# Routing the full-attention layer's experts by token: 18 dense (expert, block) units become 2 dense units and 9 pairs

## The edit

In the stage behind the full attention, tokens are sorted by their expert. A rank of each token is worked out on chip (prefix sums by matmul and scan, one-hot products for the inverse permutation). The normed tokens are stored to DRAM and fetched back in sorted order by indirect DMA on GpSimd's queue. The 1024 sorted rows form 2 blocks of 512, and a table of 9 pairs (block, expert) is worked out at run time. The weights of each pair are fetched by indirect DMA from a copy of all expert weights that is put together in DRAM earlier in the kernel, into a ring of 4 buffers. Each pair is one unit; its result is masked to the rows of its expert and added to Y. The finished rows are scattered to DRAM by indirect DMA, read back in token order and added to X. The residual MLP stays dense (2 units). The diff, cut to its core:

```diff
 
 
+class Sorted:
+
+
+
+
+    def __init__(self, layer, tiles, width):
+
+        self.layer, self.tiles, self.width = layer, tiles, width
+        self.choices = 1 if layer else 2
+        self.T = len(tiles)
+        self.rows = self.choices * self.T
+        self.sub = width // P
+        self.blocks = self.rows // self.sub
+        self.pairs = self.blocks + EXPERTS - 1
+        self.dense = len(quads(tiles)) if layer else 0
+
+        self.slot0 = 1 if layer else 0
+
+    def slot(self, p):
+        return (p + self.slot0) % W_RING
+
+
...
     with ExitStack() as ctx:
         q_dram = nc.dram_tensor("q_stack_dram", (HEADS, ROWS, SEQ), BF16, kind="Internal").ap()
         k_dram = nc.dram_tensor("k_stack_dram", (HEADS, ROWS, PADDED), BF16, kind="Internal").ap()
+        token_dram = nc.dram_tensor("token_dram", (NT * P, DIM), F32, kind="Internal").ap()
+        sorted_dram = nc.dram_tensor("sorted_dram", (2 * NT * P, DIM), F32, kind="Internal").ap()
+        expert_dram = nc.dram_tensor("expert_dram", (EXPERTS * P, 2 * FFN), F32, kind="Internal").ap()
 
...
 
-        W1 = [sb(f"W1_{k}", [P, FFN]) for k in range(2)]
-        W2 = [sb(f"W2_{k}", [P, FC, DIM]) for k in range(2)]
+        WR = sb("WR", [P, 2, 2 * FFN])
+        W1 = [WR[:, k, 0:FFN] for k in range(2)]
...
+        def pair_views(st):
+
+            n, e, b = st.pairs, EXPERTS, st.blocks
+            v = {}
...
+            v["passed"] = tab[:, 80:80 + n * (e - 1)].rearrange("p (n e) -> p n e", n=n)
+            v["expert"], v["block"] = tab[:, 192:192 + n], tab[:, 208:208 + n]
+            v["hot"] = tab[:, 224:224 + n * e].rearrange("p (n e) -> p n e", n=n)
+            v["low"], v["high"] = tab[:, 344:344 + n], tab[:, 360:360 + n]
+            v["row"] = tab[:, 376:376 + n * st.sub].rearrange("p (n s) -> p n s", n=n)
+            v["under"] = tab[:, 440:440 + n * st.sub].rearrange("p (n s) -> p n s", n=n)
...
+            def build_experts():
+
+                w1, w2 = d["L1_ffn_W1"], d["L1_ffn_W2"]
+                for e in range(EXPERTS):
+                    rows = expert_dram[e * P:(e + 1) * P, :]
+                    sp.dma_start(rows[:, 0:FFN], w1[e]).then_inc(experts_built, 16)
+                    sp.dma_start(rows[:, FFN:2 * FFN].rearrange("p (c o) -> p c o", c=FC),
+                                 w2[e].rearrange("(c p) o -> p c o", p=P)).then_inc(experts_built, 16)
+
+            def by_expert(st):
+
+                v = pair_views(st)
+                if st.dense:
+
+                    sp.wait_ge(w1_split[0], n.w[0])
+                    sp.dma_start(W1[0], d["L1_ffn_rW1"]).then_inc(w1_in[0], 16)
+
+                    sp.wait_ge(y_done, n.u + 2)
+                    sp.dma_start(W2[0], d["L1_ffn_rW2"].rearrange("(c p) o -> p c o", p=P)).then_inc(w2_in[0], 16)
+                    n.w[0] += 1
+                    n.w2[0] += 1
+                for quad in quads(st.tiles):
+                    n.xn += 1
+
+                    sp.wait_ge(xn_ready, n.xn)
+                    sp.dma_start(token_rows_of(quad), tiles_of(XN, quad)).then_inc(tokens_stored, 16)
+                n.rows_in_sum += 16 * st.rows
+
+                sp.wait_ge(row_out, n.rows_in_sum)
+                for q, quad in enumerate(quads(st.tiles)):
+                    for k in range(st.choices):
+                        at = k * st.T + quad[0]
+                        sp.dma_start(v["Y"][:, at * P:(at + len(quad)) * P].rearrange("p (t c) -> p t c", c=DIM),
+                                     sorted_dram[at * P:(at + len(quad)) * P, :].rearrange("(t p) c -> p t c", p=P))\
+                          .then_inc(row_in[q], 16)
+                for p in range(st.pairs):
+                    n.w[st.slot(p) % 2] += 1
+                n.u += st.dense + st.pairs
+
             experts(0, ALL, 0, 2)
             for dst, src in LOADS[VECTORS:]:
                 sp.dma_start(dst, src).then_inc(loaded, 16)
...
-                else:
-                    stacks(arg)
+                    n.xn += len(quads(ALL))
+                    if arg is ALL:
+                        build_experts()
+                    continue
+                stacks(arg)
+                n.xn += len(quads(arg.normed))
+                if arg is FULL:
+                    by_expert(BY_EXPERT)
+                elif kind == "l1":
                     experts(1, arg.out_tiles)
 
             sp.wait_ge(x_final, 1)
...
+            def by_expert(st):
+
+                v = pair_views(st)
+                n.xn += len(quads(st.tiles))
+
+                pool.wait_ge(xn_ready, n.xn)
+                pool.memset(v["Y"], 0.0).then_inc(y_zeroed, 1)
+                n.pairs += 1
+                m, h = st.rows, st.rows
+                which, tile = v["one_high"][:, :, 0, :], v["one_high"][:, :, 1, :]
+
+                pool.wait_ge(hot_ready, 2 * n.pairs - 1)
+                link(pool.tensor_scalar(which, tile, lane[:, 0:1], None, ALU.mult))
+                pool.tensor_tensor(tile, tile, upto128[:, 0:m].unsqueeze(2).broadcast_to([P, m, h]), ALU.mult)\
+                    .then_inc(one_high_ready, 1)
+
+                def weights(p):
+
+                    k = st.slot(p)
+                    pool.indirect_dma_start(ring[k], None, expert_dram, at_index(v["weights_at"][:, p:p + 1])).then_inc(ring_in[k], 16)
+
+                def tokens(b):
+
+                    for s in range(st.sub):
+                        at = b * st.sub + s
+                        pool.indirect_dma_start(v["tokens"][b % 2][:, s, :], None, token_dram[0:st.T * P, :],
+                                                at_index(v["from_row"][:, at:at + 1]))\
+                            .then_inc(token_in[b % 2], 16)
+
+                def spread_rows(b):
+
+                    for s in range(st.sub):
+                        at = b * st.sub + s
+                        pool.indirect_dma_start(sorted_dram, at_index(v["to_row"][:, at:at + 1]), v["Y"][:, at * P:(at + 1) * P], None)\
+                            .then_inc(row_out, 16)
+
+                pool.wait_ge(experts_built, 16 * 2 * EXPERTS)
+                pool.wait_ge(table_ready, n.pairs)
+                weights(0)
+                n.tokens[0] += len(quads(st.tiles))
+
+                pool.wait_ge(tokens_stored, 16 * n.tokens[0])
+                pool.wait_ge(ids_ready, n.pairs)
+                tokens(0)
+                weights(1)
+                tokens(1)
+                weights(2)
+                base = n.u + st.dense
+                if st.dense:
+
+                    pool.wait_ge(y_done, base + 2)
+                weights(3)
+                for p in range(st.pairs):
+                    if p + 2 < st.blocks:
+
+                        pool.wait_ge(x_split, n.xs + st.dense + p + 1)
+                        tokens(p + 2)
+                    if p + W_RING < st.pairs:
+
+                        pool.wait_ge(y_done, base + p + 3)
+                        weights(p + W_RING)
+                    b = p - (EXPERTS - 1)
+                    if b >= 0:
+
+                        pool.wait_ge(y_free, base + p + 3)
+                        spread_rows(b)
+                n.u = base + st.pairs
+                n.xs += st.dense + st.blocks
+
             for kind, arg in PLAN:
                 if kind == "moe":
                     n.xn += len(quads(ALL))
+                    n.u += len(quads(arg)) * EXPERTS
+                    n.xs += len(quads(arg))
...
+            def norm_gate(layer, seen, tiles, st=None):
 
                 bank = v_bank()
...
                 if not layer:
 
...
+            def places(st):
+
+                pe.wait_ge(picks_ready, n.picks + 1)
+                n.picks += 1
+                bank = v_bank()
+                half = st.rows * EXPERTS
+                counts = bank[:, half:2 * half].rearrange("p (e k t) -> p k e t", e=EXPERTS, k=st.choices)
+                for k, pick in enumerate((pick1b, pick2b)[:st.choices]):
+                    mine = tiles_of(pick, st.tiles)
+                    pe.matmul(bank[:, k * st.T * EXPERTS:(k + 1) * st.T * EXPERTS], not_before[:, :],
+                              mine.rearrange("p t e -> p (t e)"), start=True, stop=True, skip_group_check=True)
+                    ins = pe.matmul(counts[:, k], M("ones"), mine.rearrange("p t e -> p e t"),
+                                    start=True, stop=True, skip_group_check=True)
+                ins.then_inc(v_ready, 1)
+
+            def row_ids(st):
+
+                v = pair_views(st)
+                n.pairs += 1
+
+                pe.wait_ge(hot_ready, 2 * n.pairs)
+                pe.wait_ge(one_high_ready, n.pairs)
+                bank = v_bank()
+                for m in range(st.rows):
+                    ins = pe.matmul(bank[:, 0:2 * st.rows], v["one_low"][:, m, :], v["one_high"][:, m, :, :].rearrange("p s h -> p (s h)"),
+                                    start=(m == 0), stop=(m == st.rows - 1))
+                ins.then_inc(v_ready, 1)
+
```

(288 more changed lines are left out.)

88 lines of the change are left out of this document (78 added, 10 removed).

## The program it belongs to

```python
def _L1_ffn_ref(x, ...):
    ...
    x = x + ctx @ Wo + bo
    xn2 = _ln(x, ln2_g, ln2_b)
    xt = xn2.reshape(b * s, d)                      # d = 128
    probs = jax.nn.softmax(xt @ gate_w, axis=-1)    # 8 experts
    gate_val = jnp.max(probs, axis=-1, keepdims=True)
    expert_idx = jnp.argmax(probs, axis=-1)
    oh = jax.nn.one_hot(expert_idx, E, dtype=xt.dtype)
    xe = jnp.einsum('te,td->etd', oh, xt)
    he = jax.nn.gelu(jnp.einsum('etd,edf->etf', xe, W1) + b1[:, None, :], approximate=False)   # f = 512
    ye = jnp.einsum('etf,efd->etd', he, W2) + b2[:, None, :]
    moe_out = jnp.einsum('te,etd->td', oh, ye) * gate_val
    rm = jax.nn.gelu(xt @ rW1 + rb1, approximate=False) @ rW2 + rb2
    coef = jax.nn.softmax(xt @ coef_w + coef_b, axis=-1)
    ff = moe_out * coef[:, 0:1] + rm * coef[:, 1:2]
    return x + ff.reshape(b, s, d)
```

## Baseline

| | before |
|---|---|
| median of 3 runs (lowest to highest) | 1324.41 us (1324.04 to 1325.72) |
| span of the profiled execution, slowest core | 1325.2 us (cores: 1310.6 to 1325.2) |
| PE busy | 1135.2 us (86%) |
| PE weight loads busy | 773.1 us (58%) |
| DVE (VectorE) busy | 726.3 us (55%) |
| ACT (ScalarE) busy | 625.6 us (47%) |
| POOL (GpSimd) busy | 159.3 us (12%) |
| chain that ended last, by engine | PE 64%, DVE 21%, ACT 5%, SP queue 4%, DMA 3% |

### Its profile

One profiled execution on the slowest core, in us unless ns is written; L12 is line 12 of the kernel. 1 busy time (PEld: TensorE's weight loads), 2 busy tenths in 40 slices (PEclk: granted clock), 3 DMA queues, 4 the chain that ended last, 5 costly groups with the idle time before them and its releaser, 6 DMA issues.

```text
span 1325.2 us, 26549 instructions; the slowest of 8 cores (1310.6 to 1325.2 us)
## 1 busy us (share of the span) xinstructions
PE 1135.2 (86%) x11087; PEld 773.1 (58%) x11087; DVE 726.3 (55%) x1515; ACT 625.6 (47%) x861; POOL 159.3 (12%) x347
## 2 busy tenths in 40 slices
PE   4999999879799999979998489998799984964869
PEld 4999999634354445548996122222389972652348
DVE  5322222587787777736323788887333235634843
ACT  3434444446555555554443067777644431421663
POOL 4000000137541010020001100000000000101100
PEclk9999999878799999987999689999889997965889
DMA  5000000032121111001100311100011004203113
GB/s 148 17 17 24 17 15 3 3 39 29 22 27 25 20 25 27 3 25 27 46 25 9 37 20 20 17 11 2 25 40 43 30 9 136 67 3 86 41 43 107
DMA packets 46585, 44.01 MB, mean 33 GB/s; under 512 B 8865, under 2 KB 32514, under 8 KB 46466
## 3 DMA queue, kind: packets, MB, share of 16 engines
q1 hardware_dynamic: 44738, 38.98, 13.8%
q10 hardware_dynamic: 1728, 3.34, 0.8%
HBM read 26.04 MB, written 5.44 MB: 24 GB/s over the span
## 4 chain that ended last, share of the span: by engine, by line
PE 64%; DVE 21%; ACT 5%; SPq 4%; DMA 3%; issue 3%; POOL 0%; DVEq 0%; ACTq 0%
PE pO L1059 18%; PE banks L1046 15%; DVE negmax L1958 14%; PE pO L1261 7%; PE banks L1204 4%; PE banks L1226 4%; PE pO L1275 2%; SPq L596 2%; PE banks L1184 2%; DMA QS<-max_rows 2%; PE pO L958 2%; DVE XN L1662 1%; PE banks L987 1%; ACT PT_more L1557 1%; PE pO L1157 1%
## 5 line engine op out<-in xcount | busy, mean ns | idle before, releaser
L1958 DVE TENSOR_REDUCE negmax<-banks 128x2 f32<-128x1024 f32 (+4 forms) x384 | 396.9, 1065 | 119.4 <-PE banks L1204 65.2
L1482 ACT ACTIVATE hidden<-banks,bias 128x512 f32<-128x512 f32 (+1 forms) x300 | 190.2, 662 | 253.9 <-PE banks L1046 253.7
L1059 PEld LDWEIGHTS pO<-W,hidden 128*128 128x128 f32 x2256 | 263.4, 192 | 4.8
L1059 PE MATMUL pO<-W,hidden 128*128 128x128 f32 x2256 | 264.3, 275 | 0.0
L1802 DVE SCALAR_TENSOR_TENSOR X<-pO,coef,X 128x128 f32<-128x128 f32 x282 | 79.9, 345 | 319.8 <-PE pO L1059 319.8
L1046 PE MATMUL banks<-XS,W1S 128*128 128x512 f32 (+1 forms) x900 | 222.3, 398 | 2.7 <-ACT hidden L1482 1.8
L1557 ACT ACTIVATE XN<-banks 128x1024 f32<-128x1024 f32 x160 | 163.4, 1026 | 93.6 <-PE banks L1184 58.2
L1046 PEld LDWEIGHTS banks<-XS,W1S 128*128 128x128 f32 x900 | 164.8, 198 | 34.7 <-issue 5.0
L1204 PE MATMUL banks<-KS,QS 48*128 48x512 bf16 x704 | 135.5, 395 | 53.5 <-DVE negmax L1958 25.6
L1226 PE MATMUL banks<-QS,KS 51*128 51x512 bf16 (+3 forms) x768 | 122.6, 350 | 31.4 <-DVE negmax L1958 22.5
L1204 PEld LDWEIGHTS banks<-KS,QS 48*128 48x128 bf16 x704 | 33.8, 95 | 165.8 <-issue 104.0
(11 more groups left out here) (232 smaller groups left out, 1017.7 us busy)
## 6 DMA issues: line engine op xcount, KB each, us to landing
W<-in_L_ffn_W_dram SPq DMA_DIRECT2D x64, 256.0 KB, 2.9
k_stack_dram<-Kp ACTq DMA_DIRECT2D x12, 272.0 KB, 4.6
KS<-k_stack_dram SPq DMA_DIRECT2D x28, 102.0 KB
KS<-Kp SPq DMA_DIRECT2D x52, 51.0 KB
QS<-Qp SPq DMA_DIRECT2D x50, 48.0 KB
KS<-Kp SPq DMA_DIRECT2D x52, 34.0 KB
QS<-Qp SPq DMA_DIRECT2D x50, 32.0 KB
q_stack_dram<-Qp SPq DMA_DIRECT2D x6, 256.0 KB, 5.9
```

The source lines that it names most:

```text
L1059: ins = pe.matmul(y[:, r * P:(r + 1) * P], hidden[u % 2][:, c, r * P:(r + 1) * P], W2[k][:, c, :], start=(c == 0), stop=(c == FC - 1))
L1482: act.activation(hidden[u % 2][:, c, 0:w], pU[c][:, 0:w], ACT.Gelu, bias=bias1[k][:, c:c + 1]).then_inc(gelu_done, 1)
L1958: dve.tensor_reduce(dst, src, AX_X, ALU.max, negate=True).then_inc(a_free, 1)
```

## Timing with the edit

The kernel needs nearly the same time, 0.49% less.

The changed kernel takes 1318.77 us (median of 20 runs), the kernel before 1324.01 us beside it. The ratio is 0.9951, with a 95% interval of 0.9931 to 0.9970: some 6.5 us less (4 to 9 us by the interval; the two medians alone differ by 5.2 us). The profiled execution of the changed kernel took 1318.22 us with a span of 1316.4 us on its slowest core, core 3. A few runs, in which the cores of one die had a lower granted clock than the others and took longer, are in the medians but neither in the ratios nor in means over runs.

What follows compares the result with a forecast made beforehand. The prediction took TensorE as the limit where the change acts: -44.4 + 14 + 7 + 13 = -10 us, so 1314 us, with 1300 to 1335 in 8 of 10 cases.

Steps and rivals of the forecast that it cites:

- What is removed: Expert stage behind the full attention: 18 units become 2 + 9 = 11, removing 7 x 6.34 = 44.4 us from TensorE's path.
- The gap at the start: Start of the changed stage: row numbers, inverse permutation and token fetch idle TensorE 12 us, plus 2 us for lower clock.
- The pairs: Nine sorted units: register load, register addressing on TensorE and transposes add 0.8 us each, 7 us; the weight ring of four holds.
- The tail: Stage end, after the last addition: four scatters, read back and additions, nothing hiding them; 7.5 overlapped to 21.3 serial, taken as 13 us.
- Nothing outside the stage moves: Rest of the kernel: no cost entered the sum; copying weights in DRAM falls in the earlier expert stage and costs nothing.
- The rival on the slow side that the prediction named: GpSimd's indirect DMAs take over 4.6 us each: end 21, start 25, weight waits 13 us; +22, 1346 us; slower 0.24.

Runs made afterwards that it cites:

- both moves: Changed kernel with VectorE's bias and mask table behind the first tokens, and later pairs' weight fetches after the first token split: 1314.59 us, ratio 0.9928.

## Afterwards

### Why the prediction was right, and which of its steps missed

The prediction was 1314 us, 10 us less than before; measured were 1318.8 and 6.5 us less. Direction and range hold. That the number came so near is partly luck: a cost of 7 us that did not come stood against costs that were too small or left out.

- **What is removed** (right). Seven units at 6.34 us, 44.4 us, fully on the path. With six of the 18 units left out of the kernel before and nothing else, the kernel became 38.8 us faster, 6.5 us for each.
- **Main cause of the small gain.** TensorE runs out of work at both ends of the new stage. On the slowest core the front (up to the fourth up-projection) lost 17.8 us and the tail (from the last down-projection) 14.7 us, together 32.5 of the 44.3 us. With the scatter of the finished rows and their read back taken out, the kernel took 1306.1 us, 12 us less than with them: the tail is the largest single cost that was shown by taking it out.
- **The gap at the start** (right in kind; the size holds where VectorE was not held up). The prediction put 12 us of idle TensorE and 2 us of lower clock there, 14 in all. In the four cores of one die the loss was 14.1 us in the mean, in the other four 18.3: there VectorE waited 4.0 to 7.4 us for signals of TensorE that came late, which the prediction did not have. On the slowest core, one of these, TensorE waited 4.2 us for coefficients that VectorE transposed late, 6.7 us for the first sorted tokens' split, most of it this standstill, and 2.2 us for the second's, 13.1 us in all. The rest is mostly half clock: the second bias's matmuls took 3.42 us and the first pair's up-projection 4.52 us, against 1.8 and 2.76 at full clock. The prediction put the token fetch last in the line, and that was not what ended the gap: on core 3 the fetched tokens had been transposed by 990.96 us, and VectorE began their split only at 995.45 us. In the cores without the standstill VectorE's queue was the limit: with the table of biases and masks moved behind the first tokens, and the split of the first pair's weights behind the dense additions, their stage became 4.7 us shorter.
- **The pairs** (wrong). The prediction gave each pair (one expert's work on one block of 512 sorted rows) 0.8 us for a register load, addressing and transposes, 7 us in all. The pairs ran at 2.75 + 3.57 = 6.32 us each, as the dense units had. The weights by indirect fetch never held a pair up either, with 4.2 to 5.3 us from issue to landing for each 512 KB and four buffers.
- **The tail** (right in kind, sized nearly right for another reason). Predicted 13 us, measured 14.7. The prediction expected four scatters between 7.5 us overlapped and 21.3 us serial. Eight came in a row, since the first block's wait for its last pair is only one pair earlier. They were issued 1.24 us apart (1057.27 to 1065.99 us), the last landed 2.26 us after its start, the read back took 2.77 us. From the last pair's addition to the landing of the rows passed 10.6 us. The other 4.1 us are the two additions of the returned rows to X (1.15 and 1.05 us) and normalisations that before had run under the last unit. The Trainium skill (Perfetto Trace Analysis, "DMA Instruction — SWDGE (GPSIMD)") says that the profiled end of such an instruction is the end of writing descriptors, not of moving data. This trace agrees: GpSimd's record is 0.97 us, the landing 2.26 us.
- **Nothing outside the stage moves** (wrong). Within the stage the errors nearly cancelled: the sum was -10 us, measured were -11.9 on the slowest cores and -12.6 in the mean. But the mean core gained only 8.0 and the kernel 6.5. Ahead of the stage the mean core lost 3.0 us: the wait for the masks at the start cost 0.7 us, and half clock fell into the last 30 us of the full attention in 6 of 8 cores, where before it fell into none, which made it 2.7 us longer. Behind the stage 1.6 us more went, by a cause that was not looked for. And the cores came apart: over 18 runs the slowest one was 8.1 us above the mean of the eight, before 4.8 and 5.9 us in two sets of runs, and the cores of the die with the standstill took 1310.8 us against 1305.4. With the dense stage put back into the changed kernel, two runs gave 1326.1 and 1328.1 us against 1324.7, with the half clock in 3 of 8 cores. So the parts that the change puts ahead of the stage bring the half clock along, in a varying number of cores; how much of the kernel's time they cost was not settled.
- **The rival on the slow side that the prediction named**, in which each scatter takes over 4.6 us and pairs wait for weights (1346 us), did not come: issues are 1.24 us apart and overlap with the landing of those before them.

### What to carry to other kernels

Work saved on the limiting engine arrived in full here, but a stage that begins by working out its own order and ends by a trip through DRAM has two ends at which that engine idles. Count those ends in time, from last product to first and back, before counting the units saved; here they took three quarters of the gain. For the front look at the queue of the engine that feeds the first unit, not only at the DMA latency, and for the tail see how many scatters can be issued before the last block is done. And with a metric of the slowest core, compare all cores' stage lengths: a 4.7 us gain in four cores was worth nothing while the other four stood still.

### What the hardware showed that was not expected

- Indirect fetches and scatters of 128 rows each were issued by GpSimd every 1.21 to 1.27 us on core 3, nearly all at 0.94 to 1.00 us each, whether a row had 512 bytes or 4 KB. The Trainium skill (DMA: Bandwidth & Descriptors, "Anatomy of one DMA — SWDGE (gpsimd) path") fits 2.0 us plus bytes over 436 GB/s to one such DMA. By that, as an estimate, a scatter of 64 KB takes 2.15 us; the last one here took 2.26 us. For 512 KB of gathered weights the estimate is 3.2 us; here they took 4.2 to 5.3 us.
- Matmuls whose moving operand is addressed through a register ran at the pace of those with a fixed address: 12 in 2.75 us against 2.76.
- TensorE's semaphore increments reached VectorE late while GpSimd issued indirect fetches: on core 1 of the changed kernel one due at 975.67 us came at 986.24, where in the other die they came within 0.02 us. VectorE waited 1.6 to 7.7 us at a time for them. All five kernels with these fetches have it, in one die only and not always the same: cores 0 to 3 in the changed kernel, with the weight fetches moved (there only two cores lost much) and with both moves, cores 4 to 7 with the table moved and with the way back taken out. The same cores' traces lack 110 to 190 semaphore updates out of some 10,850. Of the 21 such waits of over 1.5 us that the profile puts down to no instruction, 17 ended 0.3 to 3.9 us after the end of the last fetch of GpSimd's burst and 4 within it. In the three kernels whose stage is dense no such wait is seen. That the fetches cause it fits this, but no run took the token fetches out, so the cause is open.
